# A post-norm two-layer attention kernel on eight cores: eight first weights in quarters, other PSUM banks, other weight rooms, other orders of the middle and the last head

### What does this kernel compute?

```python
qkv = jnp.einsum('bsd,ed->bse', x, Wqkv_w) + Wqkv_b      # 16 query heads, 1 key, 1 value head of 128
attn = softmax(causal(q @ k.T / sqrt(128)))
x = _layernorm(x + (attn @ v) @ out_w.T + out_b)          # layer 0
...
fused = x @ (Wa * col_scale[None, :])                     # per head: 120 + 8 query columns, the same for keys
q_tail = jnp.where(w_rec > 0.1, K_low, Q_low)             # the 8 columns change places with those of the keys
attn = softmax(causal(Qf @ Kf.T / sqrt(128)))
x = _layernorm(x + (attn @ V) @ Wp)                       # layer 1
```

### What was edited?

- The eight groups K, Q0, Q1, V, Q2 to Q5 of the first window are computed side by side: their weights come in eight transfers (four quarters of the 2048 input rows, two halves of the groups), each quarter after a quarter of x, and each group has a PSUM bank of its own, borrowed from the scores, the values and the statistics. These weights stay for the second window too (32 KB per partition in the place of the last two `wo` tiles), so the second window's K and V aren't loaded again.
- Which attention block carries which groups is given by a table (`FIRST_FILL`), two or three query groups for most blocks. Before, blocks 14 and 15 carried six and four, and others two or none.
- The two additional rooms lie elsewhere, so `bo` (the output bias, broadcast to 128 partitions) has a place of its own; it is loaded in four pieces from block 2 on. The transfers of `wo` are issued at other ticks, and `wo` tiles 2 and 3 wait for the last of the eight groups.
- In the middle, the two groups v of head 0 come behind the last O1 groups. In lone ticks, the layer norm of a tile is put one to two ticks earlier on VectorE, ScalarE and GpSimd.
- In the last head, the last window's groups are spread over 10 ticks, with 8 units in the two last ticks of the head before; six O2 groups, where there were eight, are carried by its steps, from two ticks later, and the loads of z are issued later.

```diff
-def step_ticks(steps, groups, n_fill=None, begin=0):
-
-    stream = [u for group in groups for u in units(group)]
+def step_ticks(steps, groups, n_fill=None, begin=0, stream=None):
+
+    stream = stream or [u for group in groups for u in units(group)]
...
+FIRST = [("K", 0), ("Q", 0), ("Q", 1), ("V", 0), ("Q", 2), ("Q", 3), ("Q", 4), ("Q", 5)]
+
+
+def from_first(group):
+    return group[2] < 2 and group[0] in ("K", "V", "Q") and (group[0], group[1]) in FIRST
...
+FIRST_FILL = {
+    2: heads_of(1, 6, 7) + heads_of(0, 8, 9),
+    3: heads_of(1, 2) + heads_of(0, 10, 11) + heads_of(1, 3, 4),
+    4: heads_of(0, 12, 13) + heads_of(1, 8, 9),
+    5: [("K", 0, 1), ("V", 0, 1)] + heads_of(0, 14, 15) + heads_of(1, 5),
+    6: heads_of(1, 10, 11),
+    7: heads_of(1, 12),
+    8: heads_of(1, 13, 14, 15),
+    14: [("K", 0, 2), ("V", 0, 2)] + heads_of(2, 0, 1),
+    15: heads_of(2, 2, 3),
+    16: heads_of(2, 4, 5, 6),
+    17: heads_of(2, 7, 8),
+    18: heads_of(2, 9, 10),
+    19: heads_of(2, 11, 12),
+    20: heads_of(2, 13, 14),
+    21: heads_of(2, 15),
+    22: [("K", 0, 3), ("V", 0, 3)] + heads_of(3, 0, 1),
+    23: heads_of(3, 2, 3),
+    24: heads_of(3, 4, 5),
+    25: heads_of(3, 6, 7),
+    26: heads_of(3, 8, 9),
+    27: heads_of(3, 10, 11),
+    28: heads_of(3, 12, 13),
+    29: heads_of(3, 14, 15),
+}
+TILE_SHARE = {1: [0, 3, 3, 3, 3, 4, 0, 0], 2: [0, 2, 3, 3, 4, 4, 0, 0], 3: [0, 2, 2, 2, 2, 2, 3, 3]}
...
 def first_fill(u):
 
     w, p = divmod(u, 8)
+    groups = list(FIRST_FILL.get(u, []))
     if w == 0:
-        if p < 6:
-            return queries_of(p, 1) + queries_of(p + 2, 0)
-        return [("K", 0, 1), ("V", 0, 1)] if p == 6 else queries_of(6, 1)
-    tiles = tiles_of(w - 1)
-    if w == 1:
-        share = [0, 3, 3, 3, 3, 4, 0, 0]
-        out = {0: queries_of(7, 1), 6: [("K", 0, 2), ("V", 0, 2)]}.get(p, [])
-        later = queries_of(0, 2) + queries_of(2, 2) if p == 6 else queries_of(1, 2) + queries_of(3, 2)
-        return out + tiles[sum(share[:p]):sum(share[:p + 1])] + (later if p >= 6 else [])
-    if w == 2:
-        share = [0, 3, 3, 3, 3, 4, 0, 0]
-        first = {0: queries_of(4, 2), 1: queries_of(5, 2), 2: queries_of(6, 2), 3: queries_of(7, 2),
-                 6: [("K", 0, 3), ("V", 0, 3)] + queries_of(0, 3),
-                 7: queries_of(1, 3) + queries_of(2, 3)}.get(p, [])
-        return first + tiles[sum(share[:p]):sum(share[:p + 1])]
-    share = [0, 1, 2, 2, 2, 2, 4, 3]
-    first = queries_of(p + 3, 3) if p < 5 else []
-    return first + tiles[sum(share[:p]):sum(share[:p + 1])]
+        return groups
+    share = TILE_SHARE[w]
+    return groups + tiles_of(w - 1)[sum(share[:p]):sum(share[:p + 1])]
+
+
+def side_by_side(one, other):
+
+    one, other = units(one), units(other)
+    return [u for c in range(0, NCH, 4) for u in one[c:c + 4] + other[c:c + 4]]
...
-lone_ticks([("K", 0, 0), ("V", 0, 0)] + [("Q", h, 0) for h in range(4)])
-TICKS[4].tags.insert(8, ("stat", 0))
-TICKS[5].tags.insert(0, ("spread", 0))
-TICKS[5].tags += [("scores", 0), ("scores", 1)]
+_first = [units((kind, h, 0)) for kind, h in FIRST]
+TICKS.append(Tick())
+TICKS[0].tags = [u for c in range(0, NCH, 4) for group in _first for u in group[c:c + 4]]
+lone_ticks([("Q", 6, 0), ("Q", 7, 0)])
+TICKS[1].tags.insert(6, ("stat", 0))
+TICKS[2].tags.insert(0, ("spread", 0))
+TICKS[2].tags += [("scores", 0), ("scores", 1)]
 for _u in range(32):
     _at = len(TICKS)
-    step_ticks(range(BLOCKS[2 * _u].steps[0], sb_last(_u) + 1), first_fill(_u))
+    _steps = range(BLOCKS[2 * _u].steps[0], sb_last(_u) + 1)
+    if _u == 0:
+        _both = side_by_side(("Q", 0, 1), ("Q", 1, 1))
+        step_ticks(_steps, [], stream=_both[:16])
+    elif _u == 1:
+        step_ticks(_steps, [], stream=_both[16:])
+    else:
+        step_ticks(_steps, first_fill(_u))
     if _u + 1 < 32:
         TICKS[_at + (1 if _u >= 8 else 0)].tags.insert(0, ("stat", _u + 1))
         TICKS[_at + (4 if _u >= 8 else 1)].tags.insert(0, ("spread", _u + 1))
 MID0 = len(TICKS)
 lone_ticks([("k", 0, 0), ("q", 0, 0), ("k", 0, 1), ("q", 0, 1)] + [("O1", 12 + j, 0) for j in range(4)]
-           + [("v", 0, 0), ("v", 0, 1)] + [("O1", 12 + j, ew) for j in range(4) for ew in range(1, 4)]
-           + window(0, 2))
+           + [("O1", 12 + j, ew) for j in range(4) for ew in range(1, 4)]
+           + [("v", 0, 0), ("v", 0, 1)] + window(0, 2))
 TICKS[-1].tags.insert(8, ("stat", SHIFT_NO[("early", 0)]))
 TICKS[-1].tags += [("spread", SHIFT_NO[("early", 0)]), ("scores", NG1), ("scores", NG1 + 1)]
 HEAD_TICK = []
+_last = []
 for _h in range(H):
     HEAD_TICK.append(len(TICKS))
     _steps = range(head_first(_h), head_last(_h) + 1)
@@ -264,11 +307,13 @@
     elif _h < H - 2:
         step_ticks(_steps, weight_major(_h + 1))
     elif _h == H - 2:
-        step_ticks(_steps, window(H - 1, 0) + window(H - 1, 1) + window(H - 1, 2), 17)
+        step_ticks(_steps[:18], window(H - 1, 0) + window(H - 1, 1) + window(H - 1, 2))
+        _last = [u for group in window(H - 1, 3) for u in units(group)]
+        step_ticks(_steps[18:], [], stream=_last[:8])
     else:
-        step_ticks(_steps[:8], window(H - 1, 3))
-        step_ticks(_steps[8:], [("O2", n // 4, n % 4) for n in range(8)], None, 2)
-lone_ticks([("O2", n // 4, n % 4) for n in range(8, 64)])
+        step_ticks(_steps[:10], [], stream=_last[8:])
+        step_ticks(_steps[10:], [("O2", n // 4, n % 4) for n in range(6)], None, 2)
+lone_ticks([("O2", n // 4, n % 4) for n in range(6, 64)])
...
+def is_lone(i):
+    return not any(tag[0] == "values" for tag in TICKS[i].tags)
...
 for _n, _l in enumerate(LOADS):
     _may = [0, 1, 2, 3]
     if _n < NW1 and GROUP_TICK[LOAD_END[_l]] <= STEP_TICK[sb_last(6)]:
         _may += [4, 5]
     elif _n >= NW1 + 4:
-        _may += [5]
+        _may += [6]
...
-        _i += 1 if _i + 4 < len(TICKS) else 0
-        do(_i, ("ln", _a, _j))
-        _i += 1
+        _ahead = is_lone(_i - 1)
+        if not _ahead:
+            _i += 1
+        (do_ahead if _ahead else do)(_i, ("ln", _a, _j))
+        if not _ahead:
+            _i += 1
         do(_i, ("rstd", _a, _j))
-        do(_i, ("apply", _a, _j))
+        (do_ahead if _ahead else do)(_i, ("apply", _a, _j))
...
-            _l = HEAD_TICK[H - 1] + 2 + _j
+            _l = HEAD_TICK[H - 1] + 6 + 2 * _j
         else:
-            _l = GROUP_TICK[("v", H - 1, 3)] + 1
+            _l = GROUP_TICK[("v", H - 1, 3)] + 1 + 2 * (_j - 2)
...
-    _u, _k = 1 + _n // 2, 2 * (_n % 2)
-    do(sb_tick(_u, _k), ("wo", _n // 4, _n % 4))
+    _i = sb_tick(3) + _n if _n < 8 else GROUP_TICK[FIRST_END] + 1 + (_n - 8) // 2 * (1 if _n < 14 else 2)
+    do(_i, ("wo", _n // 4, _n % 4))
+for _i in range(4):
+    do(sb_tick(2, 1) + _i, ("bo", _i))
...
-    ws += [row(f"ws{4 + i}", 8192 + 4096 * i, NCH * 128, BF16) for i in range(2)]
+    ws += [row(f"ws{4 + i}", 43008 + 4096 * i, NCH * 128, BF16) for i in range(2)]
+    ws += [row("ws6", 12288, NCH * 128, BF16)]
+    wf = at("wf", [128, 8 * NCH * 128], BF16, A0 + 7 * SLOT)
...
+        def bank_of(gi):
+
+            if gi >= len(FIRST):
+                return pj[gi % 2][:, :]
+            return [pj[0][:, :], pj[1][:, :], misc[:, :], s_ps[0][:, 0:512], s_ps[0][:, 512:1024], c_ps[:, :],
+                    s_ps[1][:, 0:512], s_ps[1][:, 512:1024]][gi]
...
+                        if from_first(group):
+                            i = FIRST.index(group[0:2])
+                            seen.wait_ge(wf_in[c // 4][i // 4], 16)
+                            o = c // 4 * 4096 + i * 512 + c % 4 * 128
+                            lhs = wf[:, o:o + 128]
+                        else:
+                            lhs = ws[ENTRY[load_of(group)]][:, c * 128:(c + 1) * 128]
...
+                    if not any(tag[0] == "values" for tag in tick.tags):
+                        for gi in waiting + older:
+                            square(gi)
+                        waiting, older = [], []
...
+                    for what in tick.ahead:
+                        if what[0] == "ln":
+                            moments(what[1], what[2])
+                        else:
+                            apply(what[1], what[2])
...
+                def load_first(i, m):
+                    p.dma_start(wf[:, i * 4096 + m * 2048:i * 4096 + (m + 1) * 2048],
+                                wf_d[i, m, :, :]).then_inc(wf_in[i][m], 16)
+
                 def load_wo(e, i):
+                    if e >= 2:
+                        seen.wait_ge(proj_done, GROUP_NO[FIRST_END] + 1)
...
-                load_weights(LOADS[0])
-                for i in range(4):
-                    load_x(0, i)
-                for load in LOADS[1:4]:
-                    load_weights(load)
+                load_x(0, 0)
+                load_first(0, 0)
+                load_first(0, 1)
                 p.memset(ident[:, :], 1.0).then_inc(pool_ok, 1)
                 seen.wait_ge(pool_ok, 1)
```

(84 more changed lines are left out.)

### Where does the old version spend its time?

One profiled execution on the slowest core, in us unless ns is written; L12 is line 12 of the kernel. 1 busy time (PEld: TensorE's weight loads), 2 busy tenths in 40 slices (PEclk: granted clock), 3 DMA queues, 4 the chain that ended last, 5 costly groups with the idle time before them and its releaser, 6 DMA issues.

```text
span 2013.5 us, 29821 instructions; the slowest of 8 cores (1999.8 to 2013.5 us)
## 1 busy us (share of the span) xinstructions
PE 1909.1 (95%) x9252; PEld 868.1 (43%) x9252; DVE 1036.0 (51%) x1641; ACT 935.6 (46%) x1260; POOL 422.0 (21%) x526
## 2 busy tenths in 40 slices
PE   6997898999999999979999999999999999989997
PEld 2433343444444444434444444444444444434443
DVE  0224683778788896324454444454444544543333
ACT  1334453655677762234545545545455455532221
POOL 1233333322321221011121221211212212220000
PEclk9999899999999999989999999999999999989999
DMA  9898568755843656553323223223222231954442
GB/s 153 129 155 145 141 163 175 137 107 138 170 92 62 110 125 168 123 113 56 56 48 61 53 53 64 50 56 58 51 58 48 61 62 32 185 140 139 163 146 110
DMA packets 128473, 209.34 MB, mean 104 GB/s; under 512 B 82112, under 2 KB 82112, under 8 KB 120000
## 3 DMA queue, kind: packets, MB, share of 16 engines
q0 software_dynamic: 24192, 88.09, 27.3%
q1 hardware_dynamic: 104128, 119.34, 21.5%
HBM read 227.57 MB, written 42.21 MB: 134 GB/s over the span
## 4 chain that ended last, share of the span: by engine, by line
PE 83%; DMA 7%; DVE 4%; issue 3%; POOL 1%; ACT 1%; SPq 1%; DVEq 0%; ACTq 0%; POOLq 0%
PE pj L708 62%; PE s_ps L721 10%; PE c_ps L734 9%; DMA xw<-xT 2%; DMA rr_res<-recip 2%; DMA ws<-wq 2%; DVE acc L953 1%; PE misc L770 1%; DMA rb<-rr_res 1%; PE misc L754 1%; DVE acc L932 1%; SPq L1262 0%; DMA xb_res<-z 0%; DVE z L1018 0%; DMA z<-x 0%
## 5 line engine op out<-in xcount | busy, mean ns | idle before, releaser
L848 ACT ACTIVATE pt<-s_ps,mbias 128x1024 bf16<-128x1024 f32 (+1 forms) x608 | 621.5, 1027 | 444.1 <-PE s_ps L721 420.3
L708 PE MATMUL pj<-x2T,ws 128*128 128x512 bf16 x3072 | 717.2, 380 | 11.2 <-DMA x2T<-xb_res 10.5
L708 PEld LDWEIGHTS pj<-x2T,ws 128*128 128x128 bf16 x3072 | 293.1, 98 | 349.7 <-issue 21.3
L734 PE MATMUL c_ps<-pt,v 128*128 128x512 bf16 x1216 | 336.5, 358 | 9.3 <-POOL pt L1089 5.5
L708 PE MATMUL pj<-xw,ws 128*128 128x512 bf16 x1152 | 282.1, 388 | 33.5 <-DMA xw<-xT 19.7
L953 DVE TENSOR_TENSOR acc<-acc,pt 128x1024 f32<-128x1024 f32 x216 | 268.8, 1244 | 30.6 <-ACT pt L848 22.3
L708 PE MATMUL pj<-wo,ctx 128*128 128x512 bf16 x1024 | 250.5, 384 | 17.3 <-POOL ctx L1111 17.3
L708 PE MATMUL pj<-wp,ctx 128*128 128x512 bf16 x1024 | 225.5, 382 | 8.6 <-POOL ctx L1111 8.6
L908 DVE RECIPROCAL recip<-misc 16x32 f32<-16x32 f32 x128 | 44.1, 344 | 288.2 <-PE misc L770 288.1
L1111 POOL TENSOR_TENSOR ctx<-cf,rb 128x512 bf16<-128x512 f32 x128 | 173.8, 1357 | 85.7 <-DMA rb<-rr_res 84.8
L983 DVE SCALAR_TENSOR_TENSOR z<-pj,z 128x512 f32<-128x512 f32 x128 | 87.5, 684 | 183.6 <-PE pj L708 183.1
(11 more groups left out here) (68 smaller groups left out, 1036.8 us busy)
## 6 DMA issues: line engine op xcount, KB each, us to landing
rb<-rr_res SPq DMA_DIRECT2D x128, 256.0 KB, 4.0
ws<-wq POOLq DMA_DIRECT2D x56, 512.0 KB, 7.8
z<-x SPq DMA_DIRECT2D x16, 1024.0 KB, 6.8
x_res<-z SPq DMA_DIRECT2D x16, 1024.0 KB, 4.4
ws<-wqk POOLq DMA_DIRECT2D x32, 512.0 KB, 5.7
z<-x_res SPq DMA_DIRECT2D x16, 1024.0 KB, 5.5
out<-z SPq DMA_DIRECT2D x16, 1024.0 KB, 3.9
xw<-xT POOLq DMA_DIRECT2D x16, 512.0 KB, 12.1
```

Of the source, the lines that this page charges most:

```text
L708: ins = t.matmul(pj[gi % 2][:, :], lhs, rhs, start=(c == 0), stop=(c == NCH - 1))
L734: ins = t.matmul(c_ps[:, q0:q0 + n], vb[:, c * 128:(c + 1) * 128], pt[g % N_PT][:, o:o + n], start=(st.first and m == 0), stop=(st.last an ...
L848: s.activation(pt[g % N_PT][:, 0:o + n], s_ps[g % 2][:, 0:o + n], AF.Exp, bias=mbias[sid % 4][:, :]).then_inc(exp_done, 1)
```

### How fast was the old version?

| what | us |
|---|---|
| time of three runs | 2017.74, 2024.53, 2356.89 |
| median | 2024.53 |
| profiled execution: its own time, by the span of its slowest core, 5 | 2013.5 |
| spans of the other cores | 1999.8 to 2013.3 |
| TensorE matmul busy | 1909.1 (95%) |
| ScalarE busy | 935.6 (46%) |
| VectorE busy | 1036.0 (51%) |
| GpSimd busy | 422.0 (21%) |
| chain that ended last, TensorE's share | 83% |
| chain that ended last, DMA's share | 7% |

### What did the forecast say?

TensorE was taken to bound the kernel, so only stalls could be won: start 5, weights 10, first output projection 12, middle 9, last head 5, clock 5, sum 46 us from 2024.5, rounded to 1978 us, range 1955 to 2008.

### What happened to the run time?

Faster: a run takes 1.3% less time than it did.

The changed kernel took 1995.59 us (median of all five runs, the lowest 1992.12), against 2017.74 to 2024.53 us before: a ratio of 0.9866, 95% interval 0.9831 to 0.9900. That is about 27 us less, where 46 us were forecast. Disturbed runs, over 1.5% above the fastest of their kernel (2184.84 us of the changed one, 2146.67, 2199.27 and 2356.89 us of the one before), are left out of the ratios, here and in the experiments. The profiled execution's slowest core, 3, has a span of 1990.6 us where core 5 had 2013.5.

A forecast was written before the change was run, and what follows sets the result against it.

The forecast's parts named there:

- the start: Start of the kernel: the 6.6 us beyond the first transfer become work of eight groups per quarter; about 5 us won.
- The premise: Whole kernel: TensorE bounds it, 95% of the span busy; no matmul is removed, so only stalls can be won.
- the clock: After each stall TensorE's clock comes back late; fewer stalls should win some 5 us more.
- Weights: Weight waits, 13.8 us, seen at blocks 14 and 15: even groups and no second load of K and V take 10 us.
- The first output projection's wait: Layer 0, 17.3 us for a normalised block: bias and most of `wo` loaded earlier, tiles 2 and 3 late; 12 us won.
- The middle: Wait of 10.5 us for layer 1's turned input: two groups move behind the awaited tile, its norm starts earlier; 9 us.
- The last head: Layer 1's output projection waits 8.6 us for a normalised block; z loads leave the queue: 5 us won.
- The way to the other side: DMA load only moved: weights late, half clock, `wo` doubles the row-sum wait, other gains lost; near 2045 us; slower had 0.05.

### Why was the prediction right in its direction and wrong in its size?

The forecast was 1978 us, with 0.53 for faster by over 2%. Measured were 1995.59 us and 1.34%: faster, inside the range of 1955 to 2008, but with 27 us of the 46. The main cause of what was gained: waits for inputs on TensorE disappeared, above all the 10.4 us for layer 1's turned input in the middle. That reorder, with the earlier layer norm of lone ticks, alone gave a ratio of 0.9937 (0.9917 to 0.9956), and the early part alone (start, table of fills, rooms, bias, wo) 0.9932 (0.9915 to 0.9948). The main cause of what is missing: three of the six terms of the sum were too large, most of all the start, where the turning of V had been put at nothing, and the new timing gave 6.3 us back in a wait for masks that the sum had not. All waits here are means over the eight cores' traces.

- **The premise, that TensorE bounds the kernel and only stalls can be won: held.** The matmuls are the same, and the idle time of TensorE ahead of them fell from 89.5 to 72.8 us on the mean of the cores. The other 6.4 us of the 23.0 of span are busy time (1906.8 to 1900.4 us), as the mean granted clock rose from 0.984 to 0.988; the forecast put 5 us for the clock.
- **The start, 5 us forecast from fuller first groups: wrong sign by 100 us, because the turning of V stood at nothing in the sum.** The wait for the first data did not change (18.3 and 18.1 us), since DMA stays full, as the forecast had it. At 50 us TensorE had lost 21.5 us against matmuls back to back (0.216 us for 512 columns), where it had lost 25.8 before: so far the gain was there. Then a new wait came. Eight groups side by side all end together, so V, whose group was the second to end before, is turned at 46 us instead of 32. The turning transfer was issued behind bulk transfers and took 17.5 us; before the change it took 17.7 us as well, but other groups covered it, and TensorE waited 1.0 us for V where it now waits 4.2. Between 50 and 100 us it waited 6.5 us for all its inputs instead of 1.7, at a mean granted clock of 0.94 instead of 1.00, and at 100 us it had lost 32.8 us, 29.2 before. With the second window's x held back until V was turned, the transfer took 3.5 us (on the profiled core; 4.2 on the mean), 28.0 us were lost at 100 us, and the first output projection of layer 0 began 6.6 us earlier (189.7 against 196.3 us); the mean span was 1976.5 us instead of 1983.6. That this projection began 7.2 us earlier with the whole change than before (203.5 us) is due to the next two terms. The start is the step that failed most, 8.6 us between the 5 forecast and the 3.6 lost at 100 us.
- **Weights, 10 us forecast from evener groups and from the weights loaded once less: 6.6 us.** The waits fell from 10.8 to 4.2 us, but 4.7 us of that lie in the first 200 us (5.0 to 0.3), and in blocks 14 and 15, between 300 and 350 us, where the forecast looked, only 1.9 (5.8 to 3.9). These two were not the only full blocks before: 0 to 5, 22 and 23 carried four groups each. The weight transfer on the chain near 310 us still took 21.63 us (23.83 before): the loads of that stretch are hardly quicker, TensorE only waits less for them.
- **The first output projection's wait, 12 us forecast: 3.9 us (13.7 to 9.8).** The path from the awaited block's reciprocal to its broadcast in SBUF fell only from 29.3 to 24.0 us, and TensorE's work beside it shrank from 17.2 to 15.8 us. It stayed long in large part for the reason that the forecast named and then priced too low: eight wo transfers run beside it. Without them the path took 12.3 us, though it also ran 8 us later, since the zeros that VectorE wrote in their place delayed that stage; what the wait would be without them is open.
- **The middle, 9 us forecast: 10.4 us, all of the wait.** From the first scores of layer 1 to its first output projection it took 913.6 us before. Two groups moved behind the awaited tile hide the wait: they add 6.9 us of work, and the tile lands 3.6 us sooner. The forecast gave part of it to the earlier layer norm; with the order alone, without it, the wait was 0.1 and this stage 902.6 us, against 903.3 with both. So the size was nearly right and the division of it was not.
- **The last head, 5 us forecast: 4.8 us in its stages when it was changed alone.** There the wait of layer 1's first output projection for its normalised block fell from 7.6 to 2.1 us, and 0.7 of that was given back in a wait for wp. In the whole change the wait fell from 7.6 to 2.3 us and that for wp rose by 1.7.
- **Not in the sum: the masks.** TensorE's waits for GpSimd's masks rose from 7.9 to 14.2 us. In this kernel's list of ticks GpSimd works in program order, and the mask of the next step stood behind a normalisation that waited for its broadcast row sums. The timeline of GpSimd with the whole change (start us, us, instruction, idle time before it and what ended it) shows it:

```profile
538.24 1.32 POOL L1198 TENSOR_TENSOR ctx<-cf,rb 128x512 bf16<-128x512 f32 x1 [4.21 <-DMA rb<-rr_res]
544.54 1.26 POOL L1198 TENSOR_TENSOR ctx<-cf,rb 128x512 bf16<-128x512 f32 x1 [4.98 <-DMA rb<-rr_res]
545.75 0.64 POOL L1176 TENSOR_SCALAR_AFFINE_SELECT pt<-pt 128x512 bf16<-128x512 bf16 x1
```

  GpSimd stood still for 4.98 us until the row sums landed, then normalised, and only then masked at 545.75 us; TensorE's next values began at 546.72 us after 3.79 us of waiting. The early part brings this: with it alone the masks cost 16.5 us, with the middle alone 10.6 and with the last head alone 8.6. That its table of fills put more transfers beside these row sums is likely, but no run isolated it. The sum also lacked a gain: waits ahead of the small matmuls for row sums and softmax shifts fell from 13.2 to 8.7 us.

The way to the other side that the forecast described, that the DMA load is only moved and the other gains are lost (2045 us), came true in one part: wo met the row sums. But the wait behind them did not double, it fell from 13.7 to 9.8 us, and the other gains stayed.

### What carries over to other kernels?

Where groups that were computed one after another are computed side by side to fit the arrival of data, ask which of their results has a chain behind it: here V needed a further transfer, and ending last, behind the bulk loads, it undid the gain of the start. Price a small transfer by what is queued when it is issued, not by its median over the kernel: the row sums' broadcast has a median of 4.1 us and took 12.48 us where it mattered. And to hide a latency at the end of a chain of transfers, move work behind it; starting an earlier link sooner gained here only what the queue of the last link let through: a norm that ended 7.2 us earlier brought the turned tile 2.3 us earlier.

### What the hardware did that had not been expected

The same transposing transfer took 17.5 us from issue to landing with ten 512 KB bulk transfers of the other queue outstanding (two weights, the four quarters of x, four weights), and 3.5 us with two; in the first case it landed within half a microsecond of the last quarter of x (63.7 and 63.3 us on the mean of the cores), and before the change within 0.7 us (49.6 and 50.3). The profile has its packets: between its first and last, from 50.28 to 62.21 us, 538 packets of its queue moved 0.13 MB, and 551 of the bulk queue 2.00 MB; with x held back, 544 of its queue went in 1.8 us beside 5. The Trainium skill's page "DMA: Bandwidth & Descriptors", section "Queues, rings and completion order", says that each DMA engine takes turns between its queues, a packet at a time. The trace agrees: about as many large packets as small ones went while the turn was under way. Which of the 16 engines carried which packet is not shown.
